# Gate and routed experts: records scattered, rows gathered by token, residual added in the gather

### Which function is being tuned?

```python
x = x + attention(layernorm(x))            # 2048 tokens x 512
x = x + id_experts(layernorm(x), ids)      # 4 experts, chosen by token id
xf = layernorm(x)
scores = sigmoid(xf @ gate_w.T)            # 8 experts
top, sel = top_k(scores, 2)
for k in range(2):
    xs = xf * top[:, k][:, None]
    h = silu(xs @ w1[e].T) * (xs @ w3[e].T)      # e = sel[:, k]; 512 -> 256
    routed += h @ w2[e].T                        # 256 -> 512
shared = (silu(xf @ ws1.T) * (xf @ ws3.T)) @ ws2.T
x = x + shared + routed
```

### Which lines change?

The residual rows are gathered from `ys_b` straight into `x2` with an accumulating gather, one per tile; statistics and normalising go tile by tile, with inverse roots for tile 0, tiles 1 to 3, and then each quarter. The normalised rows of all tokens are stored to a table `xn_c`. The gate weights are padded to 32 columns, and the four 128-row parts of a logit product go to four groups of 32 output partitions; a product with a summing matrix adds the parts and turns them. Two shared tiles stand beside the gate and fourteen behind it, and first products read `xT_all` directly. The sort's result is used to scatter 32 tiles of 8-byte records (token number, gain) into `rec_c`; the table is loaded back, and each routed block gathers its rows from `xn_c` by token. The gain is applied in the silu's scale and in the product with the right half. The clears of `xs_c` in the attention stage are gone, and the loops of the stage are written out. In the diff below only lines of the new kernel are kept where a whole function is replaced.

```diff
-        self.xs_c = dram("xs_c", [NB_C * P, ROW])
+        self.xn_c = dram("xn_c", [TOKENS + P, DIM])
+        self.rec_c = dram("rec_c", [NB_C * P, 2])
...
-    for t in range(TB):
-        n = NB_C - TB + t
-        pool.dma_start(keep.xs_c[n * P:(n + 1) * P, :], pad[:, :]).then_inc(keep.s_xs_c[t], 16)
+    pool.dma_start(keep.xn_c[TOKENS:, :], pad[:, 0:DIM]).then_inc(keep.s_tab, 16)
+    pool.dma_start(keep.rec_c.rearrange("(m p) t -> p m t", p=P),
+                   pad[:, DIM:].rearrange("p (m t) -> p m t", t=2)).then_inc(keep.s_tab, 16)
     pool.dma_start(keep.out[TOKENS:TOKENS + P, :], pad[:, 0:DIM]).then_inc(keep.s_add, 16)
...
-    keep.gate = ctx.enter_context(nc.sbuf_tensor("gate", [P, DC, EX_C], F32))
+    keep.gate = ctx.enter_context(nc.sbuf_tensor("gate", [P, DC, 32], F32))
...
+            xd = keep.xn_c[0:TOKENS, :].rearrange("(n p) d -> p n d", p=P)
+            def store_rows(q):
+                sp.wait_ge(s_xn, q * TB + TB)
+                sp.dma_start(xd[:, q * TB:(q + 1) * TB, :], xn[q % 2]).then_inc(s_xd[q], 16)
+            def store(j):
                 sp.wait_ge(ex.s_yf, j + 3)
...
+            def gather(j):
+                g.indirect_dma_start(out=x2[:, j, :], out_offset=None, in_=keep.ys_b,
+                                     in_offset=bass.IndirectOffsetOnAxis(ap=keep.pos_b[:, j:j + 1].bitcast(U32), axis=0),
+                                     compute_op=ALU.add).then_inc(s_g[j], 16)
+            roots = [0]
+            def inverse_root(a, b):
+                roots[0] += 1
+                pool.wait_ge(s_mv, b)
+                g.tensor_tensor(out=var[:, a:b], in0=mv[:, a:b, 1], in1=epsc[:, a:b], op=ALU.add).then_inc(s_var, 1)
+                pool.wait_ge(s_var, roots[0])
+                g.tensor_tensor(out=rstd[:, a:b], in0=var[:, a:b], in1=half[:, a:b], op=ALU.pow).then_inc(s_rstd, 1)
+            for j in range(TB):
+                gather(j)
             g.memset(half[:, :], -0.5).then_inc(s_cst, 1)
             g.memset(epsc[:, :], EPS).then_inc(s_cst, 1)
             pool.wait_ge(s_cst, 2)
...
+            inverse_root(0, 1)
+            gather(4)
+            gather(5)
+            inverse_root(1, TB)
+            gather(6)
+            gather(7)
+            gather(8)
+            inverse_root(TB, 2 * TB)
+            for j in range(9, 13):
+                gather(j)
+            inverse_root(2 * TB, 3 * TB)
+            for j in range(13, NT):
+                gather(j)
+            inverse_root(3 * TB, 4 * TB)
+            pool.wait_ge(keep.s_tab, 16 * 2)
+            pool.wait_ge(s_rec, TOPK)
+            pool.wait_ge(s_sort, POSITIONS)
+            for i in range(NT * TOPK):
+                n, k = divmod(i, TOPK)
+                if i >= RING:
+                    pool.wait_ge(s_put[i % RING], 16 * (i // RING))
+                g.indirect_dma_start(out=keep.rec_c, in_=records[:, n, k, :], in_offset=None,
+                                     out_offset=bass.IndirectOffsetOnAxis(ap=pos[:, k * NT + n:k * NT + n + 1].bitcast(U32), axis=0)
+                                     ).then_inc(s_put[i % RING], 16)
+            for s in s_put:
+                pool.wait_ge(s, 16 * (NT * TOPK // RING))
+            table = keep.rec_c.rearrange("(m p) t -> p m t", p=P)
+            pool.dma_start(slots[:, 0:HEAD, :], table[:, 0:HEAD, :]).then_inc(s_head, 16)
+            pool.dma_start(slots[:, HEAD:, :], table[:, HEAD:, :]).then_inc(s_tail, 16)
+            for s in s_xd:
+                pool.wait_ge(s, 16)
+            def tokens(m):
+                return bass.IndirectOffsetOnAxis(ap=slots[:, m, 0:1].bitcast(U32), axis=0)
+            def fetch(m):
+                pool.wait_ge(s_head if m < HEAD else s_tail, 16)
+                if m >= 2:
+                    pool.wait_ge(ex.s_T, m - 1)
+                g.indirect_dma_start(out=ex.rows[m % 2], out_offset=None, in_=keep.xn_c, in_offset=tokens(m)
+                                     ).then_inc(ex.loaded[m % 2], 16)
+            def add(m):
+                pool.wait_ge(s_add, m * 16 + 16)
+                pool.wait_ge(ex.s_yf, NT + m + 3)
+                g.indirect_dma_start(out=keep.out, out_offset=tokens(m), in_=ex.y[m % 2][:, :], in_offset=None,
+                                     compute_op=ALU.add).then_inc(s_add, 16)
+            for m in range(4):
+                fetch(m)
             for p in range(2):
+                pool.wait_ge(s_base[p], 16 * stores(NT - 2 + p))
+            for m in range(NB_C):
+                if m + 4 < NB_C:
+                    fetch(m + 4)
+                add(m)
             pool.wait_ge(s_add, 16 * NB_C + 16)
...
+            def stats(j):
+                dve.wait_ge(s_g[j], 16)
+                v.bn_stats(st[:, j, :], x2[:, j, :]).then_inc(s_st, 1)
+                dve.wait_ge(s_st, j + 1)
+                v.bn_aggr(mv[:, j, :], st[:, j, :]).then_inc(s_mv, 1)
+            def normalise(j):
+                q, r = divmod(j, TB)
+                dve.wait_ge(s_rstd, 1 if j == 0 else q + 2)
+                if q >= 2 and r == 0:
+                    dve.wait_ge(s_xd[q - 2], 16)
+                    dve.wait_ge(s_tx, (q - 2) * TB + TB)
+                v.tensor_scalar(out=xn[q % 2][:, r, :], in0=x2[:, j, :], scalar1=mv[:, j, 0:1], scalar2=rstd[:, j:j + 1],
+                                op0=ALU.subtract, op1=ALU.mult).then_inc(s_xn, 1)
+            def product(j):
+                dve.wait_ge(ex.s_sil, j + 1)
+                dve.wait_ge(ex.s_T2, j + 1)
+                v.tensor_tensor(out=ex.a[:, j % 2, :], in0=hb(j)[:, ex.right[0]:ex.right[1]], in1=ex.sil[:, j % 2, :],
+                                op=ALU.mult).then_inc(ex.s_a, 1)
+            def base(j):
+                if j == FIRST + 1:
+                    dve.wait_ge(s_lt, Q)
+                elif j:
+                    dve.wait_ge(s_base[yp(j)], 16 * stores(j) - 16)
                 dve.wait_ge(ex.s_Y, j + 3)
...
+            stats(0)
+            stats(1)
             normalise(0)
+            stats(2)
+            stats(3)
+            stats(4)
+            stats(5)
+            for j in range(1, 4):
+                normalise(j)
+            stats(6)
+            stats(7)
+            product(0)
+            stats(8)
+            stats(9)
+            for j in range(4, 8):
+                normalise(j)
+            product(1)
+            for j in range(10, 14):
+                stats(j)
+            for j in range(8, 12):
+                normalise(j)
+            stats(14)
+            stats(15)
+            base(0)
+            for j in range(12, 16):
+                normalise(j)
+            base(1)
             do = Chain(dve, s_best)
             dve.wait_ge(s_ex, 1)
             do(v.tensor_scalar(out=sc[:, :, :], in0=sc[:, :, :], scalar1=1.0, scalar2=None, op0=ALU.add))
             do(v.reciprocal(sc[:, :, :], sc[:, :, :]))
+            product(2)
+            dve.wait_ge(s_xd[2], 16)
             for n in range(NT):
                 v.max(best[:, n, :], sc[:, n, :]).then_inc(s_best, 1)
             dve.wait_ge(s_best, 2 + NT)
+            for n in range(NT // 2):
                 v.max_index(besti[:, n, :], best[:, n, :], sc[:, n, :]).then_inc(s_best, 1)
+            product(3)
+            base(2)
+            for n in range(NT // 2, NT):
+                v.max_index(besti[:, n, :], best[:, n, :], sc[:, n, :]).then_inc(s_best, 1)
+            for k in range(TOPK):
+                v.tensor_copy(records[:, :, k, 1], best[:, :, k]).then_inc(s_sort, 1)
             dve.wait_ge(s_best, 2 + 2 * NT)
             do = Chain(dve, s_pick)
             do(v.tensor_copy(chosen[:, :, :], besti[:, :, 0:TOPK].rearrange("p n k -> p k n")))
...
+            sort.ranks(v, do, lps)
+            def pause():
+                product(5)
+                base(4)
+            sort.positions(v, do, lps, pos[:, :], pause)
+            assert do.n == POSITIONS
+            product(6)
+            base(5)
+            sort.owners(v, do, ex_c[:, :])
+            for j in range(7, NT):
+                product(j)
+                base(j - 1)
+            def gained(m):
+                j = NT + m
+                dve.wait_ge(s_head if m < HEAD else s_tail, 16)
+                dve.wait_ge(ex.s_sil, j + 1)
+                dve.wait_ge(ex.s_T2, j + 1)
+                v.scalar_tensor_tensor(out=ex.a[:, j % 2, :], in0=ex.HB[j % 2][:, ex.right[0]:ex.right[1]],
+                                       scalar=slots[:, m, 1:2], in1=ex.sil[:, j % 2, :],
+                                       op0=ALU.mult, op1=ALU.mult).then_inc(ex.s_a, 1)
+            gained(0)
+            base(NT - 1)
+            for m in range(1, NB_C):
+                gained(m)
...
+            def copy_tile(j):
+                q, r = divmod(j, TB)
+                act.wait_ge(s_tx, j + 1)
+                a.copy(xT_all[:, j, :, :], xb[r][:, :].rearrange("p (c q) -> p c q", c=DC)).then_inc(s_tc, 1)
+            def silu(j):
+                act.wait_ge(ex.s_H, j + 1)
```

(202 more changed lines are left out.)

389 lines of the change are left out of this document (78 added, 311 removed).

### What did one profiled run look like?

The page is one execution under the profiler, slowest core; times in us unless marked ns, Lnnn a source line. Parts: engine busy times, 40 slices in busy tenths (PEclk is TensorE's granted clock), DMA queues, the critical chain, the costliest instruction groups (busy, mean ns, idle before and its releaser), DMA issues. The chain is left out here.

```text
span 1102.2 us, 14495 instructions
## 1 busy us (share of the span) xinstructions
PE 961.8 (87%) x3938; PEld 515.1 (47%) x3939; DVE 476.7 (43%) x1250; ACT 314.2 (29%) x596; POOL 377.0 (34%) x353
## 2 busy tenths in 40 slices
PE   4798998899898998999279998399888999999993
PEld 2344454455445553454168887134333444444441
DVE  4556565766767664674722332463552000000000
ACT  1033232323333332333323332133111232332321
POOL 2543344455644363448400000430352223233231
PEclk9798999999999998999679999599998999999997
DMA  7732444334522254553023332352574454554542
GB/s 295 168 85 65 81 87 62 68 71 90 129 59 62 54 128 88 116 144 110 35 95 133 120 129 90 92 166 96 185 268 169 103 95 88 100 87 95 91 80 38
DMA packets 50813, 118.93 MB, mean 108 GB/s; under 512 B 6160, under 2 KB 6160, under 8 KB 48976
## 3 DMA queue, kind: packets, MB, share of 16 engines
q1 hardware_dynamic: 28336, 63.97, 24.8%
q0 software_dynamic: 11216, 29.76, 12.2%
q10 hardware_dynamic: 11216, 24.65, 6.1%
HBM read 47.18 MB, written 50.07 MB: 88 GB/s over the span
## 5 line engine op out<-in xcount | busy, mean ns | idle before, releaser
L784 PE MATMUL scoresT<-QT,KT 97*128 97x128 f32 (+3 forms) x512 | 170.5, 441 | 16.8 <-DMA QT<-negs 14.3
L603 ACT ACTIVATE PT<-scoresT 128x512 f32<-128x512 f32 (+1 forms) x176 | 98.1, 559 | 181.5 <-PE scoresT L786 171.4
L1198 PE MATMUL c_H<-w,c_xT 128*128 x312 | 143.6, 603 | 0.9 <-issue 0.2
L457 DVE CUSTOM_DVE_ANT_0 maxima<-maxima,masked 128x128 f32<-128x128 f32 (+3 forms) x256 | 121.4, 506 | 51.1 <-PE maxima L761 49.4
L1253 DVE TENSOR_TENSOR c_a<-c_H,c_sil 128x256 f32<-128x256 f32 x51 | 21.6, 424 | 224.4 <-ACT c_sil L1234 224.4
L784 PEld LDWEIGHTS scoresT<-QT,KT 97*128 97x128 f32 x512 | 86.2, 192 | 57.1 <-issue 30.4
L1198 PE MATMUL c_Y<-w,c_aT 128*128 (+1 forms) x204 | 96.2, 594 | 1.8 <-ACT c_aT L1240 0.9
L761 PE MATMUL maxima<-KT,QT 96*128 96x128 f32 (+3 forms) x256 | 90.2, 406 | 1.6 <-DVE negmax L457 1.3
L1198 PEld LDWEIGHTS c_H<-w,c_xT 128*128 128x128 f32 x312 | 56.1, 189 | 62.5 <-issue 61.5
L270 POOL TENSOR_TENSOR rot<-rot 128x512 f32<-128x512 f32 x16 | 20.3, 1270 | 167.6 <-DVE rot L438 167.6
L1624 POOL DMA_INDIRECT out<-c_y,tokens_cur x39 | 61.3, 1572 | 39.0 <-POOL tokens_cur L1620 32.6
(11 more groups left out here) (229 smaller groups left out, 1601.2 us busy)
## 6 DMA issues: line engine op xcount, KB each, us to landing
xn<-xs_c SPq DMA_DIRECT2D x39, 288.0 KB, 3.4
xs_c<-pad ACTq DMA_DIRECT2D x36, 288.0 KB, 2.5
QT<-rot SPq DMA_DIRECT2D x32, 256.0 KB, 5.0
w<-in_w SPq DMA_DIRECT2D x8, 1024.0 KB, 5.6
xn<-xs_b SPq DMA_DIRECT2D x19, 256.0 KB, 2.6
ys_b<-xn ACTq DMA_DIRECT2D x19, 256.0 KB, 2.1
xs_b<-pad ACTq DMA_DIRECT2D x18, 256.0 KB, 2.6
w<-in_w SPq DMA_DIRECT2D x9, 512.0 KB, 3.5
```

The costliest lines, as they stand in the source:

```text
L457: last = v.tensor_tensor_reduce(out=part, in0=part, in1=masked[:, SEQ - w:], scale=1.0, scalar=LOWEST, op0=ALU.add, op1=ALU.max, accum_out ...
L603: a.activation(PT[j][:, heads[0]:heads[-1] + 1, :], ST[i % 2][:, 0:len(heads) * w].rearrange("p (h q) -> p h q", q=w), ACT.Exp).then_inc(s ...
L784: te.matmul(ps[:, x * w:(x + 1) * w], KT[0:QROW + 1, slot, j * P:(j + 1) * P], QT[0:QROW + 1, slot, j * P:], start=(x == 0), stop=False)
L1198: last = self.nc.tensor.matmul(out, l, r, start=(c == 0 and n == 0), stop=(c == chunks - 1 and n == len(terms) - 1))
```

### How fast was the old version?

| | |
|---|---|
| time, median of 3 (lowest to highest) | 1108.12 us (1107.21 to 1109.6) |
| profiled execution, its own time; its span | 1103.95 us; 1102.2 us |
| busy in the span: PE, PEld, DVE, ACT, POOL | 961.8, 515.1, 476.7, 314.2, 377.0 us |
| mean granted TensorE clock | 0.945 of full speed |
| PE busy in 700:720, 720:740, 740:760 us | 12.71, 17.89, 18.93 us |
| PE busy in 760:780, 780:800, 800:830, 830:860 us | 18.53, 14.97, 23.66, 26.15 us |
| PE busy in 900:1000 us | 99.72 us |
| from issue to landing: `gstage<-ys_b`, `xs_c<-gstage`, `out<-c_y` (scatter) | 3.6, 3.6, 4.7 us |

### What happened to the run time?

Slower: a run takes 0.51% more time than it did.

| | before | after |
|---|---|---|
| time, median of 20 | 1109.23 us | 1114.83 us |
| lowest to highest | 1104.2 to 1113.65 us | 1105.7 to 1123.91 us |
| profiled execution, span | 1102.2 us | 1112.5 us |

The ratio after to before is 1.0051, 95% interval 1.0031 to 1.007: half a per cent slower, where 1082 us had been forecast.

What follows compares the result with a forecast made beforehand. TensorE was taken to bound the last stage. An earlier start, shorter gate, shared tiles without VectorE waits and no token copy gave 28 us less together; a half-speed clock took back 2 to 4, giving 1082 us, range 1073 to 1095.

Steps and rivals of the forecast that it cites:

- The 32 record scatters begin near 766 and end near 807; table load and first gather are in by 816.: Behind the gate: scatters of 1.3 us each; rows arrive just before the first routed transpose needs them at 819 us.
- the forecast 82: Behind the gate: fourteen shared tiles of about 5.9 us, without the waits on VectorE, end near 821 us.
- The gate's end at about 739 us: Last landing, statistics, normalising, transposing and logits end the gate near 739 us, with two shared tiles behind it, not four.
- gathers and inverse roots end to end, 37 us: GpSimd, from 691.6 us: sixteen adding gathers at 1.9 us with the pause, plus five inverse roots of 1.3 us.
- the half-speed clock: While TensorE is sparse, its clock at half speed takes back 2 to 4 us of the gain.
- TensorE starts near 701.5 us instead of 706.0: Start of the last stage: the residual add leaves VectorE and tile 0 is normalised alone, so TensorE starts earlier.
- Logits from 14.4 to about 5 us, as column groups start together: In the gate: matmuls filling separate groups of 32 columns start together, so logits shrink from 14.4 to about 5 us.
- The 39 routed blocks stay at 6.1 us: Routed stretch: each of the 39 blocks keeps taking 6.1 us on TensorE.
- The token copy gone, 1 us at the end: End of the kernel: dropping the token copy gives about 1 us.
- The way to be slower: Routed gathers and adding scatters share a queue; landings growing to about 7 us add 35 us, giving 1117; slower: 0.05.

### Why was the prediction wrong?

1082 us had been forecast and 1114.83 measured. The main cause is writes to DRAM in pieces of 8 bytes. With records of 64 bytes and a table cleared in long rows, the changed kernel took 1081.45 us, 0.9812 of the kernel before, where with 8 bytes it took 1.0051 of it: by the ratios the small pieces cost 26.5 us, give or take 5, and without them the change brings 21 us. (Between the two profiled executions the last product starts 34.4 us earlier; 4.6 of these are in the gate, where no record is written.) Two steps of the forecast failed on the small pieces, and a third, the gate, was mis-sized. Against the forecast the start of the stage came 12.3 us late, the gate took 13.7 us more, the shared tiles 19.3 more and the routed blocks 8.8 less.

- **The clear in attention was left out of the sum.** The forecast spoke of the last stage alone and gave the start of the program no term. But the table of records is cleared there, 39 KB as 4992 pieces, and took 21.3 us; the 8 KB DMA of negated maxima issued behind it came late, and TensorE stood for 7.3 us near 70 us. With the clear alone in 39 rows of 1 KB it landed in 5.3 us, the wait was gone, the id experts ended at 686.4 instead of 700.0 us, and the kernel took 10.3 us less.

- **"The 32 record scatters begin near 766 and end near 807; table load and first gather are in by 816."** That is 50 us from the first scatter to the rows. The forecast took 1.3 us for each scatter and gave the ring of eight no wait. The issue cost was right (0.97 us and a pause of 0.30), the landing was not: a record scatter landed in 11.6 us, where the big rows of the kernel before had landed in 3.6, so that GpSimd waited 11.4 us on the ring and another 11.0 for the last scatters. The rows came 68 us after the first scatter, TensorE waited 11.8 us and went on at a granted clock of 0.50, and the 14 shared tiles took 101.3 us instead of the forecast 82. With records of 64 bytes, the weight loads still beside them, a scatter landed in 3.5 us and the 14 tiles took 82.7 us. With the eight 1 MB weight loads moved away from the 8-byte scatters the kernel took 6.7 us less and a scatter still took 6.8 us: the loads make it worse, the 8-byte pieces make it.

- **"The gate's end at about 739 us"**, 51.3 us after the id experts; measured 65.0, and 72.4 before with two more shared tiles in it. The issue cost of the adding gather was foreseen rightly (1.60 us for 1.6), as was the instant of the first one, 3.9 us after the id experts. But the forecast laid gathers and inverse roots end to end, 37 us. The roots wait for statistics of rows that have yet to land, 5.4 us after issue: two of them, with gathers behind them, waited 2.8 and 3.0 us, the last one 4.7 us. The last root was done 50.7 us after the id experts, where the forecast has 41, and the rest of the gate took 14.3 us for 10.5:

```profile
726.18 0.20 POOL L1530 TENSOR_TENSOR gvar<-gmv,gepsc 128x4 f32<-128x4 f32 x1 [2.81 <-DVE gmv L1606]
...
737.85 0.19 POOL L1530 TENSOR_TENSOR gvar<-gmv,gepsc 128x4 f32<-128x4 f32 x1 [2.96 <-DVE gmv L1606]
...
749.37 0.19 POOL L1530 TENSOR_TENSOR gvar<-gmv,gepsc 128x4 f32<-128x4 f32 x1 [4.70 <-DVE gmv L1606]
```

- **Part of the gate is the clock.** The forecast gave the half-speed clock 2 to 4 us in all. In the last 19.6 us of the gate TensorE was busy for 18.2 us at a granted clock of 0.53. With records of 64 bytes the same work took 15.5 us at 0.71, and with only the table cleared in long rows 17.3 us at 0.70. An estimate from these three stretches: in the gate's end alone the clock took 2 to 4 us or more.

- **The addition in the gather.** With gathers that do not add (issue 1.0, landing 3.6 us, the residual left out) the gate took 55.2 us instead of 65.0, and the kernel 12.6 us less. The additions that the change took from VectorE were 16 of 0.69 us, and VectorE waited for the gathers anyway (25.1 us in the changed kernel). Whether additions back on VectorE behind plain gathers would keep that gain was not run.

- **"TensorE starts near 701.5 us instead of 706.0"**: 13.8 us after the id experts; measured 12.9, against 18.2. Right.

- **Logits from 14.4 to about 5 us, as column groups start together**: 6.0 us, partly at the lower clock. Right. In the Trainium skill, "TensorE: Matmul & The Clock Gate", the part "Why this matters for your kernels" gives 2.38 times for three tiles of 32 columns; this trace, at 3.60 against 1.07 us for four of them, agrees in kind.

- **"The 39 routed blocks stay at 6.1 us"**: most took 5.81 us from block to block, all of them 229.1 us against 236.3. In the kernel before, a block's products followed its two small transposes 0.2 to 0.6 us after these began, and in the new one nearly always 0.2. The written-out program is the likely reason, since the products are the same; no run separated it from the other changes to the block, so that stays argued.

- **The token copy gone, 1 us at the end**: from the last product's start to the end of the span it took 17.1 us, and 18.8 before. Right.

- **The way to be slower was the wrong one.** The gathers and adding scatters on one software queue do not slow the routed blocks: from 900 to 1000 us an adding scatter lands in 4.9 us (4.7 before), and TensorE is busy for 99.92 of 100 us.

With the small pieces gone 21 us are measured where the forecast said 26. That this kernel's 1081.45 us stand so near the forecast's 1082 is luck twice over: the gate's 9 us too many (60.4 against 51.3) are made up by 9 us that the routed blocks gave unforeseen (228.8 against 39 times 6.1), and the kernel before ran 6 us faster on that chip (1102.97 us for 1109.23).

The Trainium skill, "DMA: Bandwidth & Descriptors", names under Specifications 512 bytes as the least transfer for line rate, and says that below it the DMA engine does a read-modify-write. The direction agrees with 21.3 us for 39 KB here; no run shows the mechanism. The size does not by itself mark where it hurts: pieces of 64 bytes are below it too, and landed in 3.5 us without slowing the stores beside them.

### What carries over to other kernels?

Price a DMA by its pieces and by what it delays, and include the small ones that set a table up: here a clear of 39 KB in 8-byte pieces made a stage that the change doesn't name 13.6 us longer than the same 39 KB in long rows, or than the four clears of 288 KB before it (within 1.3 us). Before shrinking rows to tiny records, try them padded (64 bytes were enough here; no size between was run), and lay clears out so that each partition writes one long run. Two stretches that trade work must be compared as a sum: the gate looked 7 us better only because two tiles had left it. An addition moved into a gather is not free: it lengthened issue and landing, and the engine that it relieved was waiting for those gathers.

### What did the runs show of the hardware?

- DRAM writes in pieces of 8 bytes: 4992 of them took 21.3 us from issue, the same 39 KB in 1 KB rows 5.3 us, and 312 KB in rows of 8 KB 5.8 us. A scatter of 128 records landed in 11.6 us at 8 bytes beside weight loads, in 5.4 to 6.8 us without them, and in 3.5 us at 64 bytes beside them.
- They slow others: 256 KB stores from 2.1 to 11.1 us, 1 MB loads from 6.4 to 15.9 us. The profile books this to the slowed queue: from 790 to 856 us the queue of the small writes shows 2.2% of the engines' time, and the queue of loads and stores 81.6%, which was 34.7% in the kernel before from 780 to 850 us. The share of the small writes does not show their cost.
- Reading in pieces of 8 bytes was milder: 35 KB of the table, 4480 pieces, landed in 6.5 us. So it is not the number of pieces alone that made 4992 written ones take 21.3 us.
- A gather that adds into SBUF: 1.60 us to issue and 5.4 us to land, against 0.99 and 3.6 us for the plain one of the same 256 KB.
